# A six-stage decoder on one core: one written-out list of calls per engine, in a new order

## What was changed

The loops `step(i)` and the lists `end`, `begin` and `whole_run` are gone. Each stage now returns its parts by name, and one list of calls per engine covers the whole program. The sequence of calls differs from before nearly everywhere. What each call computes, its tiles and the transfers stay. Calls that stood at fixed places of a step (bias product, diagonal, weight rounding, constants, column totals) became calls of their own. Where reuse of a buffer had rested on the order, the part now waits for its last reader; waits that had opened a stage moved to the first call that needs them.

```diff
     def tensor(pe):                       # attention
-        def step(i):
-            qk(i, 0)
-            times_v(i - 4, 2)
-            qk(i, 1)
-            times_v(i - 4, 3)
-            score(i - 1)
-            turn_p(i - 3, 0)
...
+        return calls(bias=bias, qk=qk, value=value, score=score, turn_p=turn_p, times_v=times_v, context_back=context_back,
+                     context_turn=context_turn, project=project, x_turn=x_turn)
...
         def residual(n):                  # VectorE, attention
+            upto(dve, s["ln_done"], n - 2)
             dve.wait_ge(s["proj_made"], n + 1)
...
         def add_x(n):                     # VectorE, f0
+            upto(dve, s["normed"], n - 1)
             dve.wait_ge(s["mix_turned"], n + 1)
...
         def rstd3(n):                     # GpSimd, f1
+            upto(pool, s["o_made"], n - 1)
             inv_std(pool, nc, T, MV3[k], VE3[k], RS3[k], T["eps5"], s["stats3"], s["eps_added3"], s["rstd3"], n)
...
+def scalar_order(a, m, f, x, n, g):
...
+    m.magnitude(0); m.magnitude(1); m.magnitude(2); m.to_whole(0); m.to_whole(1); m.ternary(0); f.keep_q(0); m.ternary(1); f.silu(0, 1); f.silu(0, 0)
+    f.keep_q(1); f.keep_p(0, 1); f.keep_p(0, 0); f.silu(1, 0); f.silu(1, 1); m.to_whole(2); f.keep_q(2); f.keep_p(1, 0); f.keep_p(1, 1); f.keep_q(3)
...
+def vector_order(a, m, f, x, n, g):
...
+    m.times_q(19); m.add_up(19); m.times_q(20); m.add_up(20); m.times_q(21); m.scales(); m.add_up(21); m.times_q(22); m.add_up(22); f.add_x(0)
+    m.times_q(23); f.stats(0); m.add_up(23); m.times_q(24); f.add_x(1); f.aggregate(0); m.add_up(24); f.stats(1); m.times_q(25); f.aggregate(1)
...
-                    (step, end), mix = at.tensor(pe), m0.tensor(pe)
-                    run(step, 0, n_steady)
-                    end(mix)
-                    run(mix, n_mixed, n_last)
...
+                    tensor_order(*(stage.tensor(pe) for stage in stages))
```

More of the change, by code:

```diff
@@ L48, with calls @@
 Stage = namedtuple("Stage", "sync tensor scalar vector gpsimd")
-def run(step, first, stop):
-    for i in range(first, stop):
-        step(i)
+def calls(**functions):
+    return namedtuple("Calls", functions)(**functions)
 class Chip:
@@ L152, in tensor, with bias @@
     def tensor(pe):
-        pe.wait_ge(s["proj_in"], 48)
+        def bias():
+            pe.wait_ge(s["bv_spread"], 1)
+            for h in range(C):
+                m = nc.tensor.matmul(b2[:, 0:D], bvB[:, h, :], wp[:, h, :], start=(h == 0), stop=(h == C - 1))
+            m.then_inc(s["bias_made"], 1)
         def qk(n, h):
@@ L158, in qk @@
             if h == 0:
+                if n == 0:
+                    pe.wait_ge(s["proj_in"], 48)
                 pe.wait_ge(xT_in[part(n)], 16)
@@ L295, in end @@
[L295 to L304, removed]
@@ L328, in keep_v @@
                 return
+            if n == 0:
+                act.wait_ge(s["consts"], 1)
             act.wait_ge(s["v_made"], n + 1)
@@ L351, in keep_x, with enter, bias_row @@
             nc.scalar.copy(XT[:, :, tok(n)], b1[:, 0:D].rearrange("p (c s) -> p c s", c=C)).then_inc(s["x_kept"], 1)
[L353 to L371, removed]
-    def vector(dve):
[L374 to L377, removed]
+        return calls(enter=enter, keep_p=keep_p, soften=soften, keep_v=keep_v, keep_ct=keep_ct, keep_cn=keep_cn, keep_x=keep_x)
+    def vector(dve):
+        def enter():
+            for k in range(4):
+                m = nc.vector.memset(VP[k][:, :, :], 1.0)
+            m.then_inc(s["consts"], 1)
+        def bias_row():
+            dve.wait_ge(s["bias_made"], 1)
+            nc.vector.tensor_tensor(bp2[:, :], b2[:, 0:D], bp[:, :], ALU.add).then_inc(s["bp_made"], 1)
         def mask(n, t):
@@ L398, in keep_qk @@
                 return
+            if n == 0:
+                dve.wait_ge(s["proj_in"], 48)
             dve.wait_ge(s["qk_made"], n + 1)
@@ L462, in end @@
[L462 to L470, removed]
@@ L471, in vector @@
-        return step, end
-    def gpsimd(pool):
[L474 to L477, removed]
+        return calls(enter=enter, bias_row=bias_row, mask=mask, peak=peak, keep_qk=keep_qk, sums=sums, context=context, residual=residual,
+                     stats=stats, aggregate=aggregate, norm_x=norm_x)
@@ L479, in spread, with enter, spread_bias @@
+    def gpsimd(pool):
+        def enter():
+            for name, value in (("eps5", 1e-5), ("eps8", 1e-8), ("mhalf", -0.5)):
+                nc.gpsimd.memset(T[name][:, :], value).then_inc(s["pool_consts"], 1)
+        def spread_bias():
+            pool.wait_ge(s["out_in"], 48)
+            nc.gpsimd.tensor_copy(bvB[:, :, :], bvc[:, :].unsqueeze(2).broadcast_to([P, C, P])).then_inc(s["bv_spread"], 1)
         def spread(n):
@@ L481, in spread @@
                 return
+            if n == 0:
+                pool.wait_ge(s["proj_in"], 48)
             pool.wait_ge(s["qk_kept"], n + 1)
@@ L505, in rstd @@
                 return
+            if n == 0:
+                pool.wait_ge(s["pool_consts"], 3)
+            upto(pool, s["ln_done"], n - 1)
             inv_std(pool, nc, T, MV[n % 3], VE[n % 2], RS[n % 2], T["eps5"], s["stats2"], s["eps_added"], s["rstd"], n)
-        def step(i):
-            if i == 1:
-                pool.wait_ge(s["out_in"], 48)
-                nc.gpsimd.tensor_copy(bvB[:, :, :], bvc[:, :].unsqueeze(2).broadcast_to([P, C, P])).then_inc(s["bv_spread"], 1)
-            spread(i)
-            shift(i - 1, 0)
-            shift(i - 1, 1)
-            residual(i - 4)
-            rstd(i - 6)
-            shift(i - 1, 2)
-            shift(i - 1, 3)
-            two = bass.ts(i - 7, 2)
-            if i == 7:
-                pool.wait_ge(s["later_in"], 112)
-            if 7 <= i < 15:
-                upto(pool, diag_made, 2 * (i - 7))
-                nc.gpsimd.tensor_tensor(diag[:, :, :], ident[:, :].unsqueeze(1).broadcast_to([P, 2, P]),
-                                        T["mixD"][:, two].unsqueeze(2).broadcast_to([P, 2, P]), ALU.mult).then_inc(diag_made, 1)
-                pool.wait_ge(diag_made, 2 * (i - 7) + 1)
-                nc.gpsimd.tensor_tensor(T["toep"][:, two, 0:P], T["toep"][:, two, 0:P], diag[:, :, :], ALU.add).then_inc(diag_made, 1)
@@ L529, in end, with diagonal @@
-        def end(mix):
-            spread(15); shift(14, 0); shift(14, 1); shift(14, 2); mix(0); residual(11); shift(14, 3); shift(15, 0); rstd(9); shift(15, 1)
-            residual(12); shift(15, 2); residual(13); rstd(10); shift(15, 3); mix(1); mix(2); rstd(11); mix(3); residual(14); mix(4); mix(5); rstd(12)
-            rstd(13); mix(6); mix(7); residual(15); rstd(14); mix(8); mix(9); rstd(15); mix(10); mix(11); mix(12); mix(13)
-        return step, end
+        def diagonal(k):
+            two = bass.ts(k, 2)
+            if k == 0:
+                pool.wait_ge(s["later_in"], 112)
+            upto(pool, diag_made, 2 * k)
+            nc.gpsimd.tensor_tensor(diag[:, :, :], ident[:, :].unsqueeze(1).broadcast_to([P, 2, P]),
+                                    T["mixD"][:, two].unsqueeze(2).broadcast_to([P, 2, P]), ALU.mult).then_inc(diag_made, 1)
+            pool.wait_ge(diag_made, 2 * k + 1)
+            nc.gpsimd.tensor_tensor(T["toep"][:, two, 0:P], T["toep"][:, two, 0:P], diag[:, :, :], ALU.add).then_inc(diag_made, 1)
@@ L535, in attention @@
+        return calls(enter=enter, spread_bias=spread_bias, spread=spread, residual=residual, shift=shift, rstd=rstd, diagonal=diagonal)
     return Stage(sync, tensor, scalar, vector, gpsimd)
@@ L591, in scalar, with consts @@
     def scalar(act):
-        if not skip:
+        def consts():
             nc.scalar.activation(T["ws32"][:, :], T["wscale"][:, 1:2], ACT.Identity, scale=1.0 / 32).then_inc(s["made"], 1)
@@ L595, in scalar, with sign0, magnitude, to_whole @@
             nc.scalar.activation(T["bo"][:, :], T["grp"][:, :], ACT.Identity, scale=T["bias"][:, :]).then_inc(s["made"], 1)
-            return
-        nc.scalar.activation(T["wgu0"][:, 1, :].rearrange("p (a w) -> p a w", a=2), T["wgu0_high"], ACT.Sign).then_inc(s["signed"], 1)
-        nc.scalar.activation(T["wgu0"][:, 0, :], T["wgu0_low"], ACT.Sign).then_inc(s["signed"], 1)
-        nc.scalar.activation(T["wd0"][:, :, :], T["wd0"][:, :, :], ACT.Sign).then_inc(s["signed"], 1)
-        act.wait_ge(s["staged_in"], 48)
-        staged = [T[n][:, :, :].rearrange("p r w -> p (r w)") for n in ("wg1", "wu1", "wd1_raw")]
-        for k in range(3):
+        if not skip:
+            return calls(consts=consts)
+        staged = [T[n][:, :, :].rearrange("p r w -> p (r w)") for n in ("wg1", "wu1", "wd1_raw")]
+        def sign0(k):
+            dst, src = ((T["wgu0"][:, 1, :].rearrange("p (a w) -> p a w", a=2), T["wgu0_high"]), (T["wgu0"][:, 0, :], T["wgu0_low"]),
+                        (T["wd0"][:, :, :], T["wd0"][:, :, :]))[k]
+            nc.scalar.activation(dst, src, ACT.Sign).then_inc(s["signed"], 1)
+        def magnitude(k):
+            if k == 0:
```

(155 more changed lines are left out.)

681 lines of the change are left out of this document (339 added, 342 removed).

## What the kernel has to compute

```python
x = _layernorm(x + _L0_attn_ref(x, ...))                 # causal attention, 16 heads of 16
x = _layernorm(x + _L0_xattn_ref(ctx, ctx, x, ...))      # long causal convolution of k*v outer products, times q
x = _layernorm(x + _L0_ffn_ref(x, W_g, W_u, W_d))        # rms norm, 8-bit rounding, ternary weights, silu(gate)*up, 256->1024->256
x = _layernorm(x + _L1_attn_ref(x, W_in, conv_w, ...))   # state space: projection to 1280, 4-tap conv, scan, gate, W_out
x = _layernorm(x + _L1_xattn_ref(x, k, bias, ctx, ctx, 8))  # convolution again, and a skip term
x = _layernorm(x + _L1_ffn_ref(x, w_gate, w_up, w_down)) # ternary weights, 8-bit rounding, Hadamard transform ahead of w_down
```

## Baseline

| what | value |
|---|---|
| time, median of three runs | 770.33 us |
| span of the profiled execution | 767.8 us |
| TensorE (PE) busy | 714.2 us, 93% |
| VectorE (DVE) busy | 624.8 us, 81% |
| GpSimd (POOL) busy | 539.5 us, 70% |
| ScalarE (ACT) busy | 409.4 us, 53% |
| instructions | 13506 |

### Its profile

One profiled execution on the slowest core, in us unless ns is written; L12 is line 12 of the kernel. 1 busy time (PEld: TensorE's weight loads), 2 busy tenths in 40 slices (PEclk: granted clock), 3 DMA queues, 4 the chain that ended last, 5 costly groups with the idle time before them and its releaser, 6 DMA issues. The chain is left out here.

```text
span 767.8 us, 13506 instructions
## 1 busy us (share of the span) xinstructions
PE 714.2 (93%) x4302; PEld 495.1 (64%) x4302; DVE 624.8 (81%) x1281; ACT 409.4 (53%) x656; POOL 539.5 (70%) x781
## 2 busy tenths in 40 slices
PE   5999999999997899999889999989899999999994
PEld 5777777654443577778667777765444457777783
DVE  4778877689797877775798999977999998787774
ACT  1666666620443444445487778870100348877885
POOL 2767889877667343341347877799887988999962
PEclk9999999999999999999999999999999999999998
DMA  8800000000400050000032111104000000000001
GB/s 285 362 30 2 2 2 3 1 1 1 164 0 1 0 209 2 1 1 1 5 110 83 55 56 56 55 1 126 1 1 1 0 2 1 9 22 15 15 22 35
DMA packets 12724, 33.37 MB, mean 43 GB/s; under 512 B 2672, under 2 KB 8048, under 8 KB 11376
## 3 DMA queue, kind: packets, MB, share of 16 engines
q1 hardware_dynamic: 12656, 32.52, 11.7%
HBM read 30.35 MB, written 2.16 MB: 42 GB/s over the span
## 5 line engine op out<-in xcount | busy, mean ns | idle before, releaser
L1170 PE MATMUL bank<-XT,win_late 128*128 128x256 f32 x320 | 84.1, 391 | 4.7 <-DVE ss_xc L1420 4.1
L684 DVE TENSOR_REDUCE MIX<-m_pr 128x128 f32<-128x1024 f32 x64 | 77.4, 1210 | 0.8
L1420 DVE SCALAR_TENSOR_TENSOR ss_xc<-bank,cw_late,ss_xc 128x254 f32<-128x254 f32 x144 | 66.8, 477 | 5.3 <-ACT ss_xc L1293 1.7
L632 POOL TENSOR_TENSOR m_kv<-XT,CTXT 128x512 f32<-128x512 f32 x64 | 67.7, 1082 | 4.1 <-PE bank L657 4.1
L632 POOL TENSOR_TENSOR m_kv<-CTXT 128x512 f32<-128x512 f32 x64 | 64.8, 1039 | 7.5 <-PE bank L657 7.5
L655 PE MATMUL bank<-m_kv,toep 128*128 128x512 f32 x128 | 67.4, 609 | 0.8 <-POOL m_kv L632 0.7
L541 POOL TENSOR_TENSOR f_ve<-f_mv,eps 128x1 f32<-128x1 f32 x48 | 9.7, 202 | 81.9 <-DVE f_mv L972 57.7
L1170 PEld LDWEIGHTS bank<-XT,win_late 128*128 128x128 f32 x320 | 55.9, 190 | 16.7 <-DVE ss_xc L1420 9.7
L656 PE MATMUL bank<-m_kv,toep 128*128 128x512 f32 x128 | 65.7, 595 | 0.0
L657 PE MATMUL bank<-m_kv,toep 128*128 128x512 f32 x128 | 65.4, 592 | 0.0
L1761 PE MATMUL bank<-had_last,f_ht 128*128 128x256 f32 x256 | 60.6, 383 | 2.9 <-ACT f_ht L1844 1.6
(11 more groups left out here) (245 smaller groups left out, 1890.5 us busy)
## 6 DMA issues: line engine op xcount, KB each, us to landing
MIX<-cum_rows SPq DMA_DIRECT2D x15, 512.0 KB, 3.6
toep<-toep_dram SPq DMA_DIRECT2D x2, 2048.0 KB, 11.7
X<-x_dram SPq DMA_DIRECT2D x1, 2048.0 KB, 12.6
CTXT<-ctxT_dram SPq DMA_DIRECT2D x1, 2048.0 KB, 17.6
out_dram<-f_o SPq DMA_DIRECT2D x16, 128.0 KB, 1.7
XT<-xT_dram SPq DMA_DIRECT2D x1, 1280.0 KB, 8.3
win_late<-win_dram SPq DMA_DIRECT2D x1, 1280.0 KB, 5.4
wgu<-wgu_dram SPq DMA_DIRECT2D x1, 1024.0 KB, 5.0
```

The lines of the kernel that those rows point to most:

```text
L632: m = nc.gpsimd.tensor_tensor(KV[n % 3][:, c, :, :].rearrange("p (b j) i -> p b j i", b=HB), ki, vj, ALU.mult)
L684: nc.vector.tensor_reduce(head(MIX)[:, :, a, bass.ts(h, HB), :], PR[n % 2][:, :, :, :].rearrange("p c (b j) i -> p c b j i", b=HB), op=ALU ...
L1170: m = nc.tensor.matmul(bX[(NU * g + n) % 3][:, 0:GS_], win[:, h, off:off + P], XT[:, h, bass.ts(g, GS_)], start=(h == 0), stop=(h == C - 1))
L1420: m = nc.vector.scalar_tensor_tensor(acc[:, :, sh:S], bank[:, :, 0:S - sh], cw[:, r, n:n + 1], acc[:, :, sh:S], ALU.mult, ALU.add)
```

## Forecast, written ahead of the run

The prediction took TensorE, busy 714.2 of 767.8 us, as the bound: 770.3 us less 10 us of gains (3, 3, 3 and 1) plus 2.5 us for added waits, about 763 us, 8 times in 10 between 753 and 774.

## Timing with the edit

The edit saved 3.1% of the run time.

The kernel after the change takes 747.66 us (median of four runs, 745.56 to 749.09), the kernel before 770.48 us beside it: a ratio of 0.9688, 95% interval 0.9667 to 0.9709. The profiled execution has a span of 744.0 us, against 767.8 us before.

A forecast was written before the change was run, and what follows sets the result against it.

The forecast's parts named there:

- Only the 53.6 us in which TensorE stands idle can be won: Whole kernel: TensorE's 714.2 us busy time stays; of 53.6 us idle, some 37 us are left after fixed parts.
- Attention was put at nothing: Attention stage: the sum of expected gains has no term for it.
- 3 us come back at the first border: First border, 205:235 us: of 4.4 us lost, also the wait of two turns for f_y on VectorE, 3 us return.
- 3 us in the state-space stage: State-space stage, 345:475 us: of 9.2 us that TensorE loses there, 3 us come back.
- 3 us at the second border: Border to the second mixer, 505:565 us: of 6.2 us that TensorE loses there, 3 us come back.
- 1 us in the last stage: Last stage, 660:740 us, GpSimd busy 76.1 of 80 us: of 4.8 us lost, 1 us comes back.
- The 10.5 us of idle time in the last 28 us: End of the kernel: most of this idle time is the fixed drain of the last tokens.
- The feared opposite: Last stage: one buffer's late release, with the added waits, costs 14 us, ending at 777 us; slower by over 0.2%: chance 0.25.
- The added waits cost 2.5 us: Added waits on VectorE and GpSimd: nearly all met long before; 2.5 us on the path, mainly in the last stage.

## Review

### Why the prediction was wrong

The forecast was 763 us (753 to 774), 7.5 us below; measured were 747.7 us, 22.8 us below. The direction was right, the size and the reason were not.

- **Only the 53.6 us in which TensorE stands idle can be won, since its work stays the same.** This is the step that failed. With the same 4302 instructions TensorE was busy for 696.2 us instead of 714.2 us: 18.0 of the 23.8 us by which the profiled span fell. Idle time gave only 5.8 us. The busy time of a profile is not the work alone. Of the 18.0 us, 7.6 us were the price of going back and forth between full-width matmuls and matmuls on strips of the array. Another 7.6 us were waits that the profile counts as busy, since a matmul's record outlasts the next start by 163 ns. Matmuls at half speed were 0.8 us, and 2.0 us stay open.
- **Attention was put at nothing.** It is in no term of the sum, as TensorE was hardly idle there. Yet attention with half of the first mixer took 9.6 us less, 9.4 us of them busy time. The largest part is the change between full-width matmuls and those that fill strips of 32 output columns (the probabilities times V). From start to start it takes 203 ns, against 109 to 112 ns between two full-width ones and 7 ns between those on the four strips. The old loop kept each tile's four strip calls apart, mostly between full-width work (a tile is one sequence of 128 tokens); the new list keeps the four together, which cuts the changes from 132 to 58, about 6.7 us. With this grouping alone in the old order, TensorE's busy time fell by 6.0 us, but 2.3 us came back as idle time, since the other engines' lists didn't fit; the kernel gained 3.7 us by the spans, and 767.4 us was measured. With one other call put between a tile's four strip calls in the new order, the kernel took 753.3 us, with three 775.2 us; both also add waits, so they price the placing and not the strips alone.
- **3 us come back at the first border, with VectorE as what is waited for.** The 4.4 us wait for VectorE's `f_y` went, but TensorE, being 9.6 us early, met a new wait of 3.5 us for ScalarE's sums over late-loaded weights. The stretch took 43.9 us in place of 44.7 us, and 43.9 to 45.5 us in four traces with the same lists, so no gain is shown. Yet its new order was needed: with attention new and everything behind old, the kernel took 768.6 us, and in its trace the border gave back 6.4 of the 8.4 us that TensorE was ahead.
- **3 us in the state-space stage and 3 us at the second border.** The state space with half of the second mixer gave 3.5 us, all of it counted as busy; of it 1.6 us came from fewer matmuls at half speed and 0.9 us from short waits. The first FFN, not in the sum, gave 3.0 us, mostly waits too short to show as idle. Both gains came back in three other traces with the new lists there (one had 2 us in the state space), and neither in traces with the old ones.
- **1 us in the last stage, as GpSimd is nearly full.** It gave 6.9 us, 4.3 of them idle: 1.9 us at the stage's start, 0.6 us behind it and 2.0 us in the stretch that the prediction looked at. The 10.5 us of idle time in the last 28 us stayed, as the prediction said. With the last stage put back into the old order the kernel took 757.4 us, 9.7 us more than the changed kernel, so the gain is this stage's own order's. GpSimd had the same work in the stage (155.6 and 156.2 us) and was still nearly full in its middle, 74.4 of 80 us where it had been 76.1. So a nearly full GpSimd did not bar the gain. The feared opposite, one late buffer release for 14 us, did not come with these lists.
- **The added waits cost 2.5 us.** The old order with them measured 1.0018 of before (0.9998 to 1.0038), the span 1.0 us more. By the span the term was rather too large; the interval does not exclude it.

The main cause of the measured outcome: the new lists let TensorE go on sooner from one matmul to the next. It lost 7.6 us less to changes between full-width and strip matmuls, nearly all of that in attention, where the strip calls of a tile now stand together, and some 13 us less to waits: 5.8 us that the profile shows as idle and 7.6 us that it counts as busy. The last stage's new order gives 6.9 of the 23.8 us. Open are 2.0 us of the busy time, and which of the new places, within a stage, shortens which wait.

### What to carry to other kernels

A full engine is not a bound on the time if its instructions overlap: before calling TensorE's busy time fixed, compare the time from start to start for each pair of neighbours. What is above the usual step is either a change of shape, and then matmuls that fill only strips of the array belong side by side, or a short wait that the busy time hides. Cut two traces where the same work is done, not at the same time, and split each part into busy and idle. Look at the same stage in several traces before believing a gain of 1 us. A gain in one stage is worth only what the next border lets through: here 8.4 us shrank to 2.0 us at a border that was still in its old order.

### What the runs showed of the hardware

- A change between full-width matmuls and matmuls on strips costs about 90 ns on TensorE: 203 against 112 ns with 32-column strips, 305 against 216 ns behind strips of 32 rows, and in the state space 309 against 216 ns before strips of 64 columns. In a profile it is counted as busy, so a full row of nines can hide it: 132 changes in the first 208 us.
- A record of a full-width float32 matmul outlasts the next start by 163 ns (379 against 216 ns with 256 columns), so a row of nines hides short waits too: the kernel before had 14.3 us of them on matmuls that wait for a semaphore, the kernel after 9.6 us.
- After TensorE had stood idle for 3.0 us and again for 3.75 us, pairs of 128x512 products took 1.9 to 2.05 us instead of 1.02 us just behind. That is the granted clock fallen from 2.4 towards 1.2 GHz; over 51 us it averaged 0.87. A wait there costs more than its own length.
- With three other calls put between each tile's four strip calls (48 of the 886 calls in TensorE's list moved, the other engines' lists kept) the kernel took 27.5 us more, more than the whole change brought. The list of one engine can't be judged without the lists of the others.
